# Node degrees: sums by the low seven bits and the block of the node, added up over 8 tiles in PSUM

### What does this kernel compute?

```python
deg = jax.ops.segment_sum(ew, dst, num_segments=n_nodes) + 1.0          # layer 0: sum of weights
dis = jnp.where(deg > 0, jax.lax.rsqrt(deg), 0.0)
...
ew = jnp.ones(src.shape[0], dtype=x.dtype)                              # layer 2: number of edges
deg = jax.ops.segment_sum(ew, dst, num_segments=n_nodes)
deg_inv_sqrt = jnp.where(deg > 0, jax.lax.rsqrt(jnp.where(deg > 0, deg, 1.0)), 0.0)
...
in_deg = jax.ops.segment_sum(jnp.ones_like(dst, jnp.float32), dst, num_segments=n)
log_in = jnp.log(in_deg)                                                # layer 3
```

### What does the change do?

The degree stage becomes one phase of its own, written out turn by turn in place of the hardware loop. A destination is cut into its low seven bits (a partition) and the rest (a block of 128 nodes). The one-hot matrix is now edge by low seven bits and is the weight operand of the matmul, in bf16; the moving operand has 9 blocks x 4 columns, each the column of the edge times a mask of its block, counted from the block of the first edge of 8 tiles. The 8 tiles of a pair of groups are added up in one PSUM bank, and VectorE adds 36 columns of 128 partitions per pair to the accumulator, at an offset from a register, two accumulators in turn. Of the four one-hot groups of a turn VectorE builds two, GpSimd one, and ScalarE one (as Relu of one minus the absolute distance). The transposes go. A small input, the first destination of each pair, is added.

```diff
-def degrees_phases(nc, env):
-    with ExitStack() as outer:
-        columns = outer.enter_context(nc.sbuf_tensor("columns", [P, NT, NCOLS], BF16))
-        rest = outer.enter_context(nc.sbuf_tensor("rest", [P, NT], F32))
-        with ExitStack() as ctx:
-            tag = env.tag(ctx)
-            chain = env.semaphore("chain" + tag)
-            block = ctx.enter_context(nc.Block())
-            @block.vector
-            def _(dve):
-                V = nc.vector
-                done = [0]
-                def link(ins):
-                    done[0] += 1
-                    ins.then_inc(chain, 1)
-                    dve.wait_ge(chain, done[0])
-                V.memset(columns[:, :, PARTS], 1.0)
-                left = env.eweight[:, 0:NT]
-                for part in range(PARTS):
-                    link(V.tensor_copy(columns[:, :, part], left))
-                    link(V.tensor_tensor(rest[:, :], left, columns[:, :, part], ALU.subtract))
-                    left = rest[:, :]
-        aggregate_phase(nc, env, None, None, columns, True)
...
+PAIR = 2 * GT
+BLOCKS = 1 + (PAIR * P + P - 2) // P
+NPAIRS = NT // PAIR
+DEG_BANKS = 4
...
+        mask = sb("mask", [P, 2, TURN, BLOCKS], BF16)
+        parts = sb("parts", [P, 2, TURN, BLOCKS, NCOLS], BF16)
+        onehot = sb("onehot", [P, 2, RING, GT, P], BF16)
...
-            for b in range(NB):
-                ins = nc.tensor.transpose(turned[:, b * NCOLS:(b + 1) * NCOLS], env.acc[0:NCOLS, b * P:(b + 1) * P],
-                                          env.ident[0:NCOLS, 0:NCOLS])
-            ins.then_inc(sums_turned, 1)
...
+            sp.dma_start(dst_i[:, :], env.ins["dst_tiles"]).then_inc(dst_loaded, 16)
+            sp.dma_start(base_i[:, :], env.ins["pair_starts"].to_broadcast([P, NPAIRS])).then_inc(dst_loaded, 16)
+
+        @block.gpsimd
+        def _(pool):
+            pool.wait_ge(low_ready, 1)
+            for turn in range(TURNS):
+                if turn >= 2:
+                    pool.wait_ge(paired, 2 * turn - 2)
+                for u in range(GT):
+                    t = turn * TURN + 3 * GT + u
+                    ins = nc.gpsimd.tensor_scalar(onehot[:, turn % 2, 3, u, :], env.iota[:, :], low[:, t:t + 1], None,
+                                                  ALU.is_equal)
+                ins.then_inc(built3, 1)
 
         @block.scalar
         def _(act):
+            act.wait_ge(low_ready, 1)
+            for turn in range(TURNS):
+                if turn >= 1:
+                    act.wait_ge(built1, turn)
+                for u in range(GT):
+                    t = turn * TURN + GT + u
+                    ins = nc.scalar.activation(distance[:, u, :], env.iota[:, :], ACT.Abs, bias=low[:, t:t + 1],
+                                               scale=-1.0)
+                ins.then_inc(distances, 1)
+                act.wait_ge(distances, turn + 1)
+                if turn >= 2:
+                    act.wait_ge(paired, 2 * turn - 3)
+                nc.scalar.activation(onehot[:, turn % 2, 1, :, :], distance[:, :, :], ACT.Relu, bias=1.0, scale=-1.0
+                                     ).then_inc(built1, 1)
             act.wait_ge(to_root, 1)
...
+        @block.tensor
+        def _(pe):
+            for turn in range(TURNS):
+                pe.wait_ge(parts_ready, turn + 1)
+                for half in range(2):
+                    j = turn * 2 + half
+                    if j >= DEG_BANKS:
+                        pe.wait_ge(added, j - DEG_BANKS + 1)
+                    for k in (2 * half, 2 * half + 1):
+                        pe.wait_ge((built0, built1, built2, built3)[k], turn + 1)
+                        for u in range(GT):
+                            ins = nc.tensor.matmul(sums[:, j % DEG_BANKS, 0:BLOCKS * NCOLS],
+                                                   lhsT=onehot[:, turn % 2, k, u, :],
+                                                   rhs=parts[:, turn % 2, k * GT + u, :, :].rearrange("p b c -> p (b c)"),
+                                                   start=k % 2 == 0 and u == 0, stop=k % 2 == 1 and u == GT - 1)
+                    ins.then_inc(paired, 1)
...
+            V.tensor_copy(iota_b[:, :], env.iota[:, :])
+            V.memset(columns[:, :, PARTS], 1.0)
+            V.memset(nodes[:, :, :, :], 0.0).then_inc(cleared, 1)
+            dve.wait_ge(dst_loaded, 32)
+            link(V.tensor_scalar(part_i[:, :], dst_i[:, :], P - 1, None, ALU.bitwise_and))
+            V.tensor_copy(low[:, :], part_i[:, :]).then_inc(low_ready, 1)
+            V.tensor_scalar(dst_i[:, :], dst_i[:, :], 7, None, ALU.arith_shift_right)
+            link(V.tensor_scalar(base_i[:, :], base_i[:, :], 7, None, ALU.arith_shift_right))
+            link(V.tensor_copy(low_b[:, :], part_i[:, :]))
+            V.tensor_copy(high[:, :], dst_i[:, :])
+            V.tensor_scalar(first_col[:, :], base_i[0:1, :], 2, None, ALU.logical_shift_left)
+            link(V.tensor_copy(base[:, :], base_i[:, :]))
+            V.tensor_tensor(high_b[:, :].rearrange("p (j t) -> p j t", t=PAIR),
+                            high[:, :].rearrange("p (j t) -> p j t", t=PAIR),
+                            base[:, :].unsqueeze(2).to_broadcast([P, NPAIRS, PAIR]), ALU.subtract)
+            left = env.eweight[:, 0:NT]
+            for part in range(PARTS):
+                link(V.tensor_copy(columns[:, :, part], left))
+                if part < PARTS - 1:
+                    link(V.tensor_tensor(rest[:, :], left, columns[:, :, part], ALU.subtract))
+                left = rest[:, :]
+            dve.wait_ge(cleared, 1)
+
+            def build(turn, k, built):
+                t = turn * TURN + k * GT
+                V.tensor_tensor(onehot[:, turn % 2, k, :, :], iota_b[:, :].unsqueeze(1).to_broadcast([P, GT, P]),
+                                low_b[:, t:t + GT].unsqueeze(2).to_broadcast([P, GT, P]), ALU.is_equal
+                                ).then_inc(built, 1)
+
+            def add(j, col):
+                dve.wait_ge(paired, j + 1)
+                if j >= 2:
+                    dve.wait_ge(added, j - 1)
+                a = nodes[:, j % 2, :, :].rearrange("p b c -> p (b c)")[:, bass.ds(col, BLOCKS * NCOLS)]
+                V.tensor_tensor(a, a, sums[:, j % DEG_BANKS, 0:BLOCKS * NCOLS], ALU.add).then_inc(added, 1)
+
+            batch = 8
+            cols = []
+            for turn in range(TURNS):
+                if turn >= 2:
+                    dve.wait_ge(paired, 2 * turn - 2)
+                t = turn * TURN
+                V.tensor_tensor(mask[:, turn % 2, :, :],
+                                high_b[:, t:t + TURN].unsqueeze(2).to_broadcast([P, TURN, BLOCKS]),
+                                iota_b[:, 0:BLOCKS].unsqueeze(1).to_broadcast([P, TURN, BLOCKS]), ALU.is_equal
+                                ).then_inc(chain, 1)
+                done[0] += 1
+                build(turn, 0, built0)
+                dve.wait_ge(chain, done[0])
+                V.tensor_tensor(parts[:, turn % 2, :, :, :],
+                                mask[:, turn % 2, :, :].unsqueeze(3).to_broadcast([P, TURN, BLOCKS, NCOLS]),
+                                columns[:, t:t + TURN, :].unsqueeze(2).to_broadcast([P, TURN, BLOCKS, NCOLS]), ALU.mult
+                                ).then_inc(parts_ready, 1)
+                build(turn, 2, built2)
+                if turn * 2 % batch == 0:
+                    count = min(batch, NPAIRS - turn * 2)
+                    _, more = nc.values_load_multi_w_load_instructions(
+                        first_col[0:1, turn * 2:turn * 2 + count], engines=(mybir.EngineType.DVE,), min_val=0,
+                        max_val=N_NODES // P * NCOLS,
+                        skip_runtime_bounds_check_because="a destination is a node's number, and PAD_NODE is N_NODES")
+                    cols += more
+                if turn >= 1:
+                    for j in (turn * 2 - 2, turn * 2 - 1):
+                        add(j, cols[j])
+            for j in (NPAIRS - 2, NPAIRS - 1):
+                add(j, cols[j])
+            dve.wait_ge(added, NPAIRS)
+            link(V.tensor_tensor(nodes[:, 0, :, :], nodes[:, 0, :, :], nodes[:, 1, :, :], ALU.add))
+            found = nodes[:, 0, 0:NB, :]
+            link(V.tensor_tensor(degree[:, :, 0], found[:, :, 0], found[:, :, 1], ALU.add))
+            link(V.tensor_tensor(degree[:, :, 0], degree[:, :, 0], found[:, :, 2], ALU.add))
+            V.tensor_copy(degree[:, :, 1], found[:, :, PARTS])
```

More of the change, by code:

```diff
@@ L999, in degrees_phases, with degrees_phase @@
+BLOCKS = 1 + (PAIR * P + P - 2) // P
+NPAIRS = NT // PAIR
+DEG_BANKS = 4
+def degrees_phase(nc, env):
     with ExitStack() as ctx:
         tag = env.tag(ctx)
[L1001 to L1005, removed]
@@ L1006, in degrees_phases, with sb, sem @@
-        block = ctx.enter_context(nc.Block())
-        @block.tensor
-        def _(pe):
-            for b in range(NB):
```

(35 more changed lines are left out.)

### Where does the old version spend its time?

The page is one execution under the profiler, slowest core; times in us unless marked ns, Lnnn a source line. Parts: engine busy times, 40 slices in busy tenths (PEclk is TensorE's granted clock), DMA queues, the critical chain, the costliest instruction groups (busy, mean ns, idle before and its releaser), DMA issues. The chain is left out here.

```text
span 11132.7 us, 148365 instructions
## 1 busy us (share of the span) xinstructions
PE 5337.8 (48%) x24419; PEld 4454.2 (40%) x24419; DVE 5590.9 (50%) x17054; ACT 2448.2 (22%) x6677; POOL 7412.1 (67%) x8009
## 2 busy tenths in 40 slices
PE   3344444445777743443577754443444344444444
PEld 1233333333566643332466643333333333333333
DVE  7533333334477753334588864444444444444444
ACT  2322222223577740001465630000000000000002
POOL 6577767771377747774377747776777677767772
PEclk9999975556877765555677765555555555555556
DMA  1122222222555553221466642222222222222221
GB/s 28 35 53 53 53 55 53 53 53 97 200 159 158 158 117 83 53 53 40 135 172 169 170 120 53 53 53 57 53 53 53 57 53 53 53 57 53 53 53 38
DMA packets 944105, 880.00 MB, mean 79 GB/s; under 512 B 445670, under 2 KB 788304, under 8 KB 937458
## 3 DMA queue, kind: packets, MB, share of 16 engines
q0 software_dynamic: 266240, 603.67, 20.5%
q1 hardware_dynamic: 664148, 252.56, 8.9%
q10 hardware_dynamic: 13344, 20.50, 0.9%
HBM read 778.91 MB, written 117.36 MB: 81 GB/s over the span
## 5 line engine op out<-in xcount | busy, mean ns | idle before, releaser
L355 PE MATMUL sums<-onehot,rows 128*128 128x128 f32 x11648 | 3016.7, 441 | 4379.7 <-DVE rows L370 2488.4
L355 PEld LDWEIGHTS sums<-onehot,rows 128*128 128x128 f32 x11648 | 2593.0, 328 | 4804.1 <-DVE rows L370 2676.9
L289 POOL DMA_INDIRECT rows<-Ftab,idx x3328 | 3144.6, 945 | 1057.9 <-issue 1003.5
L398 DVE TENSOR_TENSOR acc<-acc,sums 128x128 f32 (+1 forms) x6240 | 1787.4, 286 | 2485.1 <-PE sums L355 1837.4
L289 POOL DMA_INDIRECT rows<-Htab,idx x2496 | 2358.4, 945 | 908.8 <-issue 617.1
L370 DVE TENSOR_TENSOR rows<-rows,W 128x512 f32<-128x512 f32 x832 | 575.9, 692 | 1869.0 <-DMA rows<-Ftab,idx 1869.0
L552 POOL DMA_INDIRECT big<-Ktab,idx x832 | 791.6, 951 | 574.5 <-DMA idx<-kidx_groups 324.4
L552 POOL DMA_INDIRECT big<-FTtab,idx x832 | 814.2, 979 | 463.6 <-issue 398.6
L84 DVE TENSOR_TENSOR onehot<-iota_near,dloc 128x512 f32<-128x512 f32 x1560 | 1064.1, 683 | 0.5 <-issue 0.2
L316 ACT ACTIVATE rows<-rows,eweight 128x128 f32<-128x128 f32 x1664 | 531.2, 390 | 1565.5 <-DMA rows<-Htab,idx 1565.5
L1209 ACT COPY staged<-acc 128x512 f32 (+1 forms) x28 | 17.3, 617 | 3280.8 <-PEq L1247 3222.1
(11 more groups left out here) (241 smaller groups left out, 4990.7 us busy)
## 6 DMA issues: line engine op xcount, KB each, us to landing
win<-Dtab SPq DMA_DIRECT2D x832, 68.0 KB
win<-Qtab SPq DMA_DIRECT2D x832, 64.0 KB
rows<-Ftab,idx POOLq DMA_INDIRECT x3328
Ktab<-kv SPq DMA_DIRECT2D x49, 1024.0 KB
rows<-Htab,idx POOLq DMA_INDIRECT x2496
idx<-in_src_groups SPq DMA_DIRECT2D x1664, 2.0 KB
headflags<-rowflags ACTq DMA_DIRECT2D x2, 10010.0 KB, 93.3
big<-Ktab,idx POOLq DMA_INDIRECT x832
```

What stands on the lines that cost most here:

```text
L289: nc.gpsimd.indirect_dma_start(rows[:, k, u, :], None, table, bass.IndirectOffsetOnAxis(ap=idx[:, k, u:u + 1], axis=0)).then_inc(fetched[k ...
L355: ins = nc.tensor.matmul(sums[:, k % BANKS, u, :], lhsT=rows[:, k, u, :], rhs=onehot[:, k, u, :], start=True, stop=True)
L398: nc.vector.tensor_tensor(a, a, sums[0:M, k % BANKS, u, :], ALU.add).then_inc(added, 1)
```

### How fast was the old version?

| | us |
|---|---|
| median of 3 runs (11145.87 to 11148.07) | 11146.47 |
| profiled execution, its own time | 11134.53 |
| its span in the profile | 11132.7 |
| span: VectorE busy | 5590.9 |
| span: ScalarE busy | 2448.2 |
| span: GpSimd busy | 7412.1 |
| span: TensorE matmul busy | 5337.8 |

### What did the forecast say?

The degree stage lies wholly on the path, with VectorE pacing its turns: 17 us ahead, 52 x 2.8 = 146 us of turns, 7 behind, 170 us instead of 345. Forecast 10971 us, range 10925 to 11010 us.

### Faster or slower?

The edit saved 1.3% of the run time.

The kernel took 11002.76 us (median; 10999.95 to 11005.16), the kernel before 11146.97 us in the same comparison: a ratio of 0.987, 95% interval 0.9857 to 0.9883, a gain of 144 us. The profiled execution of after took 11001.91 us.

A forecast was written before the change was run, and what follows sets the result against it.

The forecast's parts named there:

- The stage lies on the path: Degree stage: nothing of the first layer starts before it ends; stage 170 us instead of 345, a gain of 175 us.
- What the gain is made of: Degree turns: VectorE's additions fall from sixteen to two, offsets come eight at a time every fourth turn, GpSimd keeps four tiles.
- four tiles left, 2.4 us: GpSimd in each degree turn: four one-hot tiles instead of eight at 605 ns, 2.4 us.
- VectorE should pace the turns: Degree turns: three engines nearly level, two turns of buffers, VectorE sets the pace, 52 x 2.8 = 146 us.
- VectorE's turn of 2.8 us: VectorE per degree turn: two builds 1.35 us, product 0.75, mask 0.25, two small additions 0.45, about 2.8 us.
- ScalarE was put at 2.4 us a turn: ScalarE per degree turn: four distances at 390 ns, one Relu near 579 ns, two short waits on itself, about 2.4 us.
- The fixed parts: Degree stage outside its turns: some 17 us ahead instead of 23, about 7 us behind instead of 19.
- The way to the other side: Degree turns: waits between engines run them in series, 7.6 us each, 395 us, kernel 11220 us; slower by over 0.2%: 0.04.

### Why was the prediction right in direction and short by 31 us?

The forecast was 10971 us, with 10925 to 11010 us as the range; 11002.76 us lies in it, near its slow end. The forecast gain was 175 us, the measured one 144.

- The stage lies on the path, and what it loses the kernel gains: right. The stage became 146 us shorter (345.5 to 199.3), the kernel's median 144.
- What the gain is made of: right in kind. The forecast had VectorE freed of fourteen of its sixteen additions a turn and of most loading of offsets, and GpSimd of four of its eight tiles. The main cause of the measured gain is that VectorE, which set the old turn, has far less to do: in the 52 turns before it was busy for 240 of 303 us and stood idle for 52 more; after, it is busy for 134 us. With sixteen additions a turn put back, and GpSimd's four tiles left as they are, the turns went from 178.9 to 223.3 us, so the smaller number of additions is worth 44 of the 124 us gained in the turns; with the row of numbers and the mask that VectorE reads moved to PSUM, where VectorE alone then sets the turn, the same additions cost 93.8 us, 129 ns each.
- The other 80 us of that gain are not parted by a run. Two things can be sized from the trace as estimates: an addition of the new shape costs 0.13 us where one of the old started every 0.20, some 60 us for 832 of them, and the 52 us of idle time are gone. That idle time lay where the old loop went round and the offsets were loaded; the new turns are written out and load fewer offsets, and no run tells the two apart. No run left GpSimd its eight tiles either. Twelve of them ran in 7.07 us in one stretch of the trace before, so eight need about 4.7 us: without its smaller share GpSimd would have held the turn near that, by this estimate, and not at 3.44.
- The step that failed was the price of GpSimd's work, "four tiles left, 2.4 us", and with it "VectorE should pace the turns". The forecast priced a tile at the 605 ns of the kernel before and named no way in which it could grow. After the change a tile takes 918 ns, GpSimd is never idle in the turns, and it paces them at 3.44 us. The price had held because VectorE's builds there read one input, the row of numbers from 0 to 127, from PSUM; the change moved that input to SBUF and added two more instructions, mask and product, with both inputs in SBUF. With the row of numbers and the mask in PSUM a tile took 625 ns, the turn 2.29 us and the kernel 10921 us (0.9811 of before; the change 0.987); with only the two builds reading the row from PSUM a tile took 735 ns and the turn 2.71 us; with the builds reading float32 in place of bf16, but still two inputs from SBUF, nothing moved (918 ns). So the collision of VectorE's two-input instructions with GpSimd took back 60 us of turns, more than the whole shortfall.
- VectorE's turn of 2.8 us was too high, which by luck hid part of that error: with the row and the mask in PSUM it needs 2.29 us. The forecast had added up durations, 672 ns for a build, but on VectorE an instruction starts before the one in front has ended: with the row and the mask in PSUM a build lasted 680 ns, and the product behind it started 610 ns after the build's start. Had VectorE been sized at 2.29 us, the 2.4 us of GpSimd and ScalarE would have set the turn, and the forecast would have missed by about 20 us more. The range held because it let a turn reach 3.6 us, not because it foresaw what made it 3.44.
- ScalarE was put at 2.4 us a turn; it was busy for 95.3 of the 178.9 us, 1.83 a turn, and did not set the pace.
- The fixed parts were about right: 17 us ahead of the turns against 13.9 measured, where several of the passes over 832 elements took 0.59 us instead of 1.1, and 7 behind against 6.5.
- The way to the other side, turns in series at 7.6 us, did not show: the engines overlap, at 3.44 us a turn.

The Trainium skill, page "SBUF — State Buffer", section "Who interferes with whom", says that a VectorE instruction with two SBUF inputs contends with a GpSimd instruction that reads SBUF; the runs agree, 918 ns against 625 ns for a tile with and without such instructions beside it. The Trainium skill says on the same page, section "SBUF: two separate sides", that whichever of the two starts first has the port for the whole instruction and the other is fully blocked. By that rule alone, as an estimate, a turn would be VectorE's 2.09 us of such instructions (2.29 less 0.20 for the two additions, both with the row and the mask in PSUM) and GpSimd's four tiles (2.33 us undisturbed, in a timeline with the row and the mask in PSUM) one after the other, 4.4 us; 3.44 was measured, so here they block each other only in part.

### What carries over to other kernels?

When a change gives an engine less work, price that work in its new company: look for what else reads the same memory at the same time, and for what the old code did to keep apart (here an input copied to PSUM for no reason that shows in its line). If GpSimd works beside VectorE, give VectorE's two-input instructions one input from PSUM, or leave GpSimd out: in this stage a helper that is held up was worth less than none (178.9 us of turns with it, 151.1 without), and one that is not held up was worth 32 us (119.3). And add up a pipelined engine's turn from the distances between starts, not from durations.

### What did the runs show of the hardware that had not been expected?

Leaving GpSimd out made the stage's turns faster (151.1 us) than the change with its help (178.9). The loss goes both ways: beside GpSimd, VectorE's build from SBUF took 751 ns, without it 681. Bf16 bought VectorE nothing in these comparisons, whose inputs are repeated along an axis: 681 ns with both inputs bf16 from SBUF and GpSimd silent, 679 with a float32 row from PSUM.
